# Splitting four GpSimd steps of an attention unit from two instructions each into four

## The chip, the cores and the metric

The kernel runs on one core of a Trainium2 chip. The metric is the device time of one execution in microseconds (us), as the median of several runs. The profile is of one execution; its times are counted from the start of its span.

Engines are called as the profile calls them: PE is TensorE (PEld its weight loads), DVE is VectorE, ACT is ScalarE, POOL is GpSimd, SP is SyncE. [...]

## The reference

The input x holds 32 batches of 256 rows with 256 columns; adj is 256 by 256. Four residual blocks follow one another, each on a normalised x:

```python
x = x + _L0_gnn_ref(_layernorm(x, axis=-1), adj, L0_gnn_weight, L0_gnn_bias)
x = x + _L0_ffn_ref(_layernorm(x, axis=-1), L0_ffn_weight)
x = x + _L1_gnn_ref(_layernorm(x, axis=-1), adj, L1_gnn_Wq, L1_gnn_Wk, L1_gnn_Wv)
x = x + _L1_ffn_ref(_layernorm(x, axis=-1), L1_ffn_W, L1_ffn_b)
```

The second block scales the whole normalised x by 448 over its largest magnitude and rounds it to an 8-bit float with 3 bits of mantissa:

```python
x_scale = FP8_MAX / jnp.maximum(x_amax, 1e-12)
x_fp8 = jnp.clip(x2d * x_scale, -FP8_MAX, FP8_MAX).astype(jnp.float8_e4m3fn)
```

The third is an attention without softmax: the products of queries and keys are multiplied by adj, divided by each row's norm, and applied to the values. The fourth is a small network over eight decoded nibbles that adds marks to 32 columns of the rows that a mask picks.

## The kernel before, in words

x lies in SBUF for the whole run (`x_all`), as 64 tiles of 128 rows by 256 columns; the normalised rows lie in `xn_all`. The work goes in 16 units (`UNITS`) of 4 tiles (`UT`), which are two batches (`UB`) of two tiles (`NT`). A first part computes the first block unit by unit and finds the largest magnitude. A second part, `phase_b(k)`, takes the second and the third block together: for unit k it computes the attention, and for unit k + 3 (`AHEAD`) it prepares the rounded rows of the 8-bit block. A last part computes the network.

Each engine has its own program, written out in the order in which it runs, and the engines are tied by semaphores alone. An instruction that waits holds back everything behind it on its engine. Units 2 to 12 of GpSimd's `phase_b` are a hardware loop, the rest is written out.

The rounding to 8 bits is spread over engines. GpSimd scales the rows into `buf_w` (`scale_up`, L444); DVE takes the exponents into `buf_m` (`take_exponents`, L1275); GpSimd bounds them (`at_least_normal`, L452, "least magic"); DVE adds them to the scaled rows into `buf_t` (`add_magic`, L1423); GpSimd takes the difference into `q_rows` (`rounded`, L461), which TensorE transposes (`turn_q`, L920) for the block's matmuls (L926).

GpSimd's other steps of a unit are these. `low_relations` (L483) computes the low part `rel_low` of the masked relations, four instructions of 256 columns, of which the first and the third wait for ScalarE's `rel_high` (L683); TensorE's `attend` (L997) needs it. `pair_squares` (L475) adds squares in two instructions of 256 columns; `sum_squares` (L1007) needs it. `add_rows` (L469) adds the last normalised rows to x for the output, which SyncE then stores; the last of them, for unit 15, stands among the first steps of the network.

So in `phase_b(k)` GpSimd's order is: `scale_up(k + 3)`, `add_rows(k - 2)`, `at_least_normal(k + 3)`, `low_relations(k)`, `pair_squares(k)`, `rounded(k + 3)`. TensorE's order is: `qk(k)` (L963), `turn_q(k + 2)`, `values(k, 0)` (L973), `ffn(k + 2)` (L926), `relations(k)` (L984), `values(k, 1)`, `turn_x(k + 1)` (L945), `attend(k, 0)`, `attend(k, 1)`, `sum_squares(k)`. Ahead of the phases GpSimd runs `at_least_normal(1)`, `rounded(1)`, `at_least_normal(2)`, `scale_up(3)`, `rounded(2)`, `low_relations(0)`, `at_least_normal(3)`, `pair_squares(0)`, `rounded(3)`.

Of the kernel before, what the change touches and what calls it, by code (L numbers as in the profile page):

```python
# [18 lines left out]
P = 128  # L19
# [37 lines left out]
def adj_ffn_kernel(nc, x, adj, adj_turned, gnn_w, gnn_b, ffn_w, wq, wk, wv_turned, mlp, layers, ge, out):  # L57
# [33 lines left out]
    with ExitStack() as ctx:  # L91
# [85 lines left out]
        def tiles(buf):  # L177
            return buf[:].rearrange("p (t d) -> p t d", d=D)
# [87 lines left out]
        def half(buf, k, b):  # L266
            t = UT * k + NT * b
            return buf[:, bass.ds(t, NT), :] if not isinstance(k, int) else buf[:, t:t + NT, :]

        def half_of(buf, b):  # L270
            return buf[:, b * BW:(b + 1) * BW]

# [130 lines left out]
        def _(pool):  # L403
# [33 lines left out]
            def scale_up(k):  # L437

                if after(k, 4):
                    pool.wait_ge(ss_done, k - 3)  # L440
                else:
                    pool.wait_ge(exponent_ready, k)
                for b in range(UB):
                    ins = pool.tensor_tensor(tiles(buf_w)[:, NT * b:NT * (b + 1)], half(xn_all, k, b),  # L444
                                             fscale_up[:].unsqueeze(1).to_broadcast([P, NT, D]), ALU.mult)
                ins.then_inc(scaled_ready, 1)

            def at_least_normal(k):
                pool.wait_ge(exponent_ready, k + 1)
                stand_alone(pool, "pool")  # L450
                for b in range(UB):
                    ins = pool.tensor_scalar(half_of(buf_m, b), half_of(buf_m, b), MOST_MAGIC, LEAST_MAGIC, ALU.min, ALU.max)  # L452
                ins.then_inc(magic_ready, 1)

            def rounded(k):

                pool.wait_ge(summed_ready, k + 1)
                if after(k, 1):
                    pool.wait_ge(q_turned, k)
                for b in range(UB):  # L460
                    ins = pool.tensor_tensor(q_rows[:, NT * b:NT * (b + 1), :].rearrange("p t d -> p (t d)"),  # L461
                                             half_of(buf_t, b), half_of(buf_m, b), ALU.subtract)
                ins.then_inc(q_ready, 1)

            def add_rows(k):

                pool.wait_ge(ln_rows[3], k + 1)
                for b in range(UB):
                    ins = pool.tensor_tensor(half(x_all, k, b), half(x_all, k, b), half(xn_all, k, b), ALU.add)  # L469
                ins.then_inc(base_ready, 1)  # L470

            def pair_squares(k):
# [1573 lines left out]
```

## Time and profile before

| | us |
|---|---|
| median of 3 runs | 457.64 |
| lowest and highest of them | 457.34 and 457.75 |
| the profiled execution's own time | 457.35 |
| its span | 455.6 |

The 1.75 us between the profiled execution's time and its span lie around the program. The mean granted clock of TensorE over the span is 0.97 of full speed. TensorE is busy for 91% of the span, DVE for 86%, ScalarE for 71%, GpSimd for 58%. These are averages over three parts with different limits; the part that the change touches, from about 143 us to 412 us, has to be read by itself.

### The profile page before, as it was taken

How to read it: one execution, taken by the hardware profiler on the slowest of the kernel's cores; microseconds unless marked ns; L12 is line 12 of the kernel's file. 1: busy time of each engine (PE TensorE's matmuls, PEld its weight loads, DVE VectorE, ACT ScalarE, POOL GpSimd, SP SyncE). 2: the span in 40 equal slices, each digit the busy share in tenths (PEclk: the TensorE clock that was granted, in tenths of full speed). 3: DMA queues.
4: the chain of work that ended last, by engine and by line, in shares of the span. 5: the costliest groups of instructions: out<-in, count | busy, mean ns of one | idle time of the engine just before them, and what ended most of it. 6: DMA issues, size and time to landing. Idle time of an engine off the chain costs nothing.

```text
span 455.6 us, 9547 instructions
## 1 busy us (share of the span) xinstructions
PE 415.1 (91%) x2742; PEld 363.9 (80%) x2742; DVE 391.0 (86%) x1108; ACT 321.9 (71%) x791; POOL 263.9 (58%) x267
## 2 busy tenths in 40 slices
PE   8989999999966989999999999999999999487990
PEld 7878787878865888999999999999999989474540
DVE  4889999999889797899999999999999889886740
ACT  2387878777734367889888898889888987435840
POOL 3424242333201656999999999999999544715105
PEclk9999999999999899999999999999999999879995
DMA  7887000000000000011101110011101111101000
GB/s 250 312 243 221 0 0 0 0 0 0 1 0 1 1 1 3 0 46 46 46 0 46 46 46 20 26 46 46 41 5 46 47 47 46 46 3 50 5 1 12
DMA packets 19509, 20.47 MB, mean 45 GB/s; under 512 B 872, under 2 KB 19360, under 8 KB 19360
## 3 DMA queue, kind: packets, MB, share of 16 engines
q1 hardware_dynamic: 18416, 19.38, 12.9%
q10 hardware_dynamic: 688, 0.66, 0.5%
q0 software_dynamic: 384, 0.19, 0.3%
q8 instruction: 10, 0.16, 0.1%
q14 instruction: 11, 0.09, 0.1%
HBM read 11.74 MB, written 8.49 MB: 44 GB/s over the span
## 4 chain that ended last, share of the span: by engine, by line
PE 59%; DVE 23%; issue 8%; ACT 4%; POOL 3%; DVEq 2%; DMA 1%; SPq 0%; POOLq 0%; ACTq 0%
PE psum L997 9%; PE psum L963 9%; PE psum L973 9%; PE psum L984 9%; DVE stats L1200 5%; DVE amax_u L1345 4%; DVE x_all L1337 4%; PE psum L945 3%; PE psum L926 3%; PE psum L1007 2%; PE psum L858 2%; PE psum L841 2%; PE psum L1088 2%; PE psum L920 2%; PE psum L870 2%
## 5 line engine op out<-in xcount | busy, mean ns | idle before, releaser
L428 POOL TENSOR_TENSOR x_all<-x_all,q_rows 128x1024 f32 (+1 forms) x16 | 37.7, 2354 | 77.9 <-DVE buf_w L1224 39.1
L483 POOL TENSOR_TENSOR rel_low<-buf_r,rel_high 128x256 fp32r<-128x256 f32 x64 | 59.4, 950 | 28.7 <-ACT rel_high L683 27.7
L567 ACT ACTIVATE xn_all<-x_all,nmean (+1 forms) x120 | 59.6, 498 | 6.2 <-ACT nmean L662 2.8
L578 ACT ACTIVATE xn_all<-x_all,shift,rstd (+1 forms) x120 | 62.2, 593 | 2.0 <-DVE shift L1264 1.2
L469 POOL TENSOR_TENSOR x_all<-x_all,xn_all (+1 forms) x32 | 45.9, 1456 | 14.7 <-DVE v_high L1746 12.6
L1200 DVE BATCH_NORM_STATS2 stats<-x_all 128x6 f32 (+1 forms) x128 | 44.6, 408 | 1.7 <-DMA x_all<-in_x 1.2
L461 POOL TENSOR_TENSOR q_rows<-buf_t,buf_m 128x512 bf16<-128x512 f32 x30 | 40.0, 1355 | 9.5 <-DVE buf_t L1423 9.5
L675 ACT CAST qk_t_high<-psum 128x512 fp32r<-128x512 f32 x32 | 18.5, 578 | 20.7 <-PE psum L963 20.7
L655 ACT ACTIVATE buf_n<-x_all,shift,rstd 128x256 f32 (+1 forms) x60 | 32.7, 594 | 0.0
L858 PE MATMUL psum<-adj_t,buf_w 128*128 128x256 f32 x128 | 29.6, 384 | 3.1 <-DVE buf_w L1224 3.1
L858 PE MATMUL psum<-adj_t,buf_n 128*128 128x256 f32 x128 | 29.7, 385 | 1.8 <-DVE buf_n L1224 1.5
L858 PEld LDWEIGHTS psum<-adj_t,buf_w 128*128 128x128 f32 x128 | 23.7, 190 | 8.8 <-issue 5.9
L858 PEld LDWEIGHTS psum<-adj_t,buf_n 128*128 128x128 f32 x128 | 23.7, 190 | 7.4 <-issue 4.5
L1476 DVE TENSOR_TENSOR buf_r<-psum,adj_nat 128x512 f32<-128x512 f32 x32 | 22.1, 691 | 8.2 <-PE psum L984 6.3
L870 PE MATMUL psum<-gnn_w_sb,buf_m 128*128 128x256 f32 x128 | 29.1, 380 | 0.0
L1486 DVE SCALAR_TENSOR_TENSOR x_all<-psum,rstd,x_all 128x256 f32 (+1 forms) x64 | 27.2, 481 | 2.2 <-DVE rstd L1481 2.0
L870 PE MATMUL psum<-gnn_w_sb,buf_t 128*128 128x256 f32 x128 | 29.0, 380 | 0.0
L997 PE MATMUL psum<-v_high,rel_low 128*128 128x256 f32 x128 | 27.1, 293 | 1.0 <-POOL rel_low L483 1.0
L452 POOL TENSOR_SCALAR buf_m<-buf_m 128x512 f32<-128x512 f32 x30 | 17.9, 614 | 17.3 <-DVE buf_m L1275 17.3
L997 PE MATMUL psum<-v_high,rel_high 128*128 128x256 f32 x128 | 27.8, 298 | 0.0
L984 PE MATMUL psum<-qk_t_high,xn_t_high 128*128 128x256 f32 x128 | 27.0, 292 | 0.3 <-DVE qk_t_low L1268 0.3
L870 PEld LDWEIGHTS psum<-gnn_w_sb,buf_t 128*128 128x128 f32 x128 | 24.2, 190 | 3.6 <-DVE x_all L1337 0.4
(229 smaller groups left out, 1266.4 us busy)
## 6 DMA issues: line engine op xcount, KB each, us to landing
out<-x_all SPq DMA_DIRECT2D x16, 512.0 KB, 2.9
x_all<-in_x SPq DMA_DIRECT2D x15, 512.0 KB, 4.3
mlp_sb<-in_mlp SPq DMA_DIRECT2D x1, 1255.5 KB, 8.6
x_all<-in_x SPq DMA_DIRECT2D x2, 256.0 KB, 3.4
adj_t<-in_adj_turned ACTq DMA_DIRECT2D x1, 256.0 KB, 3.4
gnn_w_sb<-in_gnn_w ACTq DMA_DIRECT2D x1, 256.0 KB, 4.4
ffn_w_sb<-in_ffn_w SPq DMA_DIRECT2D x1, 256.0 KB, 7.8
q_t<-in_wv_turned SPq DMA_DIRECT2D x1, 256.0 KB, 8.0
```

Source lines behind the costliest of these rows:

```text
L461: ins = pool.tensor_tensor(q_rows[:, NT * b:NT * (b + 1), :].rearrange("p t d -> p (t d)"), half_of(buf_t, b), half_of(buf_m, b), ALU.subt ...
L469: ins = pool.tensor_tensor(half(x_all, k, b), half(x_all, k, b), half(xn_all, k, b), ALU.add)
L483: ins = pool.tensor_tensor(rel_t[1][:, b, m], rel_32[:, b, m], rel_t[0][:, b, m].bitcast(F32), ALU.subtract)
L567: ins = act.activation(xn_all[:, UT * k + i, :], x_all[:, UT * k + i, :], ACT.Square, bias=nmean[:, i:i + 1], accum_out=squares[:, i:i + 1])
L578: ins = act.activation(xn_all[:, UT * k + i, :], x_all[:, UT * k + i, :], ACT.Identity, scale=rstd[:, n, i:i + 1], bias=shift[:, n, i:i + 1])
L858: mm = pe.matmul(psum[:, Y[b], e * N:(e + 1) * N], xn_a[par][:, b * NT + m, e * P:(e + 1) * P], adj_t[:, m, :], start=m == 0, stop=m == NT ...
L870: mm = pe.matmul(psum[:, G[b], h * D:(h + 1) * D], y_t[par][:, b, e, h * P:(h + 1) * P], gnn_w_sb[:, e, :], start=e == 0, stop=e == DT - 1)
L963: mm = pe.matmul(psum[:, QK[o], :], qk_w[w][:, e, o * P:(o + 1) * P], xn_t[x][:, e].rearrange("p b n -> p (b n)"), start=i == 0, stop=i == ...
L973: mm = pe.matmul(psum[:, VB[b], m * D:(m + 1) * D], xn_t[x][:, e, b, m * P:(m + 1) * P], wv_t[w][:, e, :], start=i == 0, stop=i == len(ste ...
L984: mm = pe.matmul(psum[:, REL[b], m * N:(m + 1) * N], xn_t[x][:, e, b, m * P:(m + 1) * P], qk_t[q][:, e, b, :], start=i == 0, stop=i == len ...
L997: mm = pe.matmul(psum[:, ATT[b], h * D:(h + 1) * D], rel_t[r][:, b, m, h * P:(h + 1) * P], v_sb[v][:, b, m, :], start=i == 0, stop=i == le ...
L1200: ins = dve.bn_stats(stats[:, i], tile_of(x_all, k, i))
```

## The change

Four of GpSimd's steps are written with one instruction for each of the four tiles of a unit (256 columns) in place of one for each of the two batches (512 columns). What is computed, the order of the steps, the waits and the semaphores they raise (by the last instruction of a step) stay as they are. `low_relations` and `pair_squares` are not touched.

```diff
+        def tile_at(k, i):
+            return UT * k + i
+
+        def part_of(buf, i):
+            return buf[:, i * D:(i + 1) * D]
...
-                for b in range(UB):
-                    ins = pool.tensor_tensor(tiles(buf_w)[:, NT * b:NT * (b + 1)], half(xn_all, k, b),
-                                             fscale_up[:].unsqueeze(1).to_broadcast([P, NT, D]), ALU.mult)
+                for i in range(UT):
+                    ins = pool.tensor_tensor(part_of(buf_w, i), xn_all[:, tile_at(k, i), :],
+                                             fscale_up[:].to_broadcast([P, D]), ALU.mult)
...
-                for b in range(UB):
-                    ins = pool.tensor_scalar(half_of(buf_m, b), half_of(buf_m, b), MOST_MAGIC, LEAST_MAGIC, ALU.min, ALU.max)
+                for i in range(UT):
+                    ins = pool.tensor_scalar(part_of(buf_m, i), part_of(buf_m, i), MOST_MAGIC, LEAST_MAGIC, ALU.min, ALU.max)
...
-                for b in range(UB):
-                    ins = pool.tensor_tensor(q_rows[:, NT * b:NT * (b + 1), :].rearrange("p t d -> p (t d)"),
-                                             half_of(buf_t, b), half_of(buf_m, b), ALU.subtract)
+                for i in range(UT):
+                    ins = pool.tensor_tensor(q_rows[:, i, :], part_of(buf_t, i), part_of(buf_m, i), ALU.subtract)
...
-                for b in range(UB):
-                    ins = pool.tensor_tensor(half(x_all, k, b), half(x_all, k, b), half(xn_all, k, b), ALU.add)
+                for i in range(UT):
+                    t = tile_at(k, i)
+                    ins = pool.tensor_tensor(x_all[:, t, :], x_all[:, t, :], xn_all[:, t, :], ALU.add)
```

The instructions of GpSimd in its loop, from the row additions to the bounding of the exponents, before:

```order
L467 REGISTER_ALU
L469 ISA
L469 TENSOR_TENSOR x_all<-x_all,xn_all 128x512
L469 ISA
L469 TENSOR_TENSOR x_all<-x_all,xn_all 128x512
L449 REGISTER_ALU
L452 TENSOR_SCALAR buf_m<-buf_m 128x512 x2
```

and in the changed kernel, at the same place (its line numbers are 6 higher):

```order
L472 REGISTER_ALU
L475 ISA
L475 TENSOR_TENSOR x_all<-x_all,xn_all 128x256
L475 ISA
L475 TENSOR_TENSOR x_all<-x_all,xn_all 128x256
L475 ISA
L475 TENSOR_TENSOR x_all<-x_all,xn_all 128x256
L475 ISA
L475 TENSOR_TENSOR x_all<-x_all,xn_all 128x256
L455 REGISTER_ALU
L458 TENSOR_SCALAR buf_m<-buf_m 128x256 x4
```

Nothing has moved past anything else; each step has twice its instructions at half the width, and where an address depends on the loop's unit, each has a register instruction of the sequencer (ISA) ahead of it.

GpSimd's instructions ahead of the phases, from the first bounding of exponents to the first low relations, before:

```order
L452 TENSOR_SCALAR buf_m<-buf_m 128x512 x2
L461 TENSOR_TENSOR q_rows<-buf_t,buf_m 128x512 x2
L452 TENSOR_SCALAR buf_m<-buf_m 128x512 x2
L444 TENSOR_TENSOR buf_w<-xn_all,fscale_up 128x512 x2
L461 TENSOR_TENSOR q_rows<-buf_t,buf_m 128x512 x2
L483 TENSOR_TENSOR rel_low<-buf_r,rel_high 128x256 x4
```

and in the changed kernel:

```order
L458 TENSOR_SCALAR buf_m<-buf_m 128x256 x4
L467 TENSOR_TENSOR q_rows<-buf_t,buf_m 128x256 x4
L458 TENSOR_SCALAR buf_m<-buf_m 128x256 x4
L450 TENSOR_TENSOR buf_w<-xn_all,fscale_up 128x256 x4
L467 TENSOR_TENSOR q_rows<-buf_t,buf_m 128x256 x4
L489 TENSOR_TENSOR rel_low<-buf_r,rel_high 128x256 x4
```

Here too the order stands, with addresses that are constants. The programs of the other engines are the same row for row.

## Rows read from the trace of the kernel before

**Rows 1.** Windows: stretch, busy us (instructions) of PE, PEld, DVE, ACT, POOL; clock, DMA.
```profile
235.00:250.00 15.00, 15.00 (x119) 13.96 (x118) 13.98 (x36) 12.98 (x32) 14.11 (x15) 1.00 0.10 35
```

**Rows 2.** The chain that ended last: start us, length us, what.
```profile
...
212.06 3.10 PE psum L997 x24
...
227.04 3.09 PE psum L997 x24
```

**Rows 3.** Timeline of GpSimd, one unit of the loop: start, length, instructions, idle before.
```profile
...
202.96 2.03 POOL L444 TENSOR_TENSOR buf_w<-xn_all,fscale_up 128x512 f32<-128x512 f32 x2
204.95 2.99 POOL L469 TENSOR_TENSOR x_all<-x_all,xn_all  x2
207.91 1.20 POOL L452 TENSOR_SCALAR buf_m<-buf_m 128x512 f32<-128x512 f32 x2
209.92 3.96 POOL L483 TENSOR_TENSOR rel_low<-buf_r,rel_high 128x256 fp32r<-128x256 f32 x4 [0.82 <-ACT rel_high L683]
213.85 1.43 POOL L475 TENSOR_TENSOR buf_w<-buf_w 128x256 f32<-128x256 f32 x2
215.24 2.71 POOL L461 TENSOR_TENSOR q_rows<-buf_t,buf_m 128x512 bf16<-128x512 f32 x2
...
```

**Rows 4.** The same timeline in narrow windows, for the later instructions of a step.
```profile
206.19 1.75 POOL L469 TENSOR_TENSOR x_all<-x_all,xn_all  x1
...
208.48 0.62 POOL L452 TENSOR_SCALAR buf_m<-buf_m 128x512 f32<-128x512 f32 x1
...
211.43 2.46 POOL L483 TENSOR_TENSOR rel_low<-buf_r,rel_high 128x256 fp32r<-128x256 f32 x2
213.15 0.74 POOL L483 TENSOR_TENSOR rel_low<-buf_r,rel_high 128x256 fp32r<-128x256 f32 x1
...
214.54 0.73 POOL L475 TENSOR_TENSOR buf_w<-buf_w 128x256 f32<-128x256 f32 x1
...
216.48 1.47 POOL L461 TENSOR_TENSOR q_rows<-buf_t,buf_m 128x512 bf16<-128x512 f32 x1
```

**Rows 5.** Row additions: engine, count, ns least/median/most, first and last start.
```profile
L469 POOL TENSOR_TENSOR x_all<-x_all,xn_all x32: 1262/1293/1762, 189.8 to 410.1; - x22, 128x512 f32<-128x512 f32 x10
L469 POOLq FUSED_REGOPS  x22: 70/77/93, 186.4 to 336.2; - x22
```

**Rows 6.** Timeline of all engines, the same unit: DVE and ScalarE beside GpSimd.
```profile
201.24 0.60 DVE L1497 SCALAR_TENSOR_TENSOR adj_t<-xn_all,iota_down 128x256 f32<-128x256 f32 x1
...
206.10 0.69 DVE L1275 TENSOR_SCALAR buf_m<-buf_w 128x1024 int32<-128x1024 int32 x1
...
210.68 0.70 DVE L1264 TENSOR_TENSOR shift<-nmean,rstd 128x4 f32<-128x4 f32 x1
210.74 0.61 ACT L683 CAST rel_high<-buf_r 128x512 fp32r<-128x512 f32 x1
...
211.31 1.27 DVE L1423 SCALAR_TENSOR_TENSOR buf_t<-xn_all,fscale,buf_m 128x1024 f32<-128x1024 f32 x1
```

**Rows 7.** Timeline of GpSimd: the low relations of unit 2 and of unit 13.
```profile
194.98 3.95 POOL L483 TENSOR_TENSOR rel_low<-buf_r,rel_high 128x256 fp32r<-128x256 f32 x4 [1.04 <-ACT rel_high L683]
...
359.48 2.94 POOL L483 TENSOR_TENSOR rel_low<-buf_r,rel_high 128x256 fp32r<-128x256 f32 x4 [4.37 <-ACT rel_high L683]
```

**Rows 8.** Timeline of all engines ahead of the phases.
```profile
154.86 2.04 POOL L444 TENSOR_TENSOR buf_w<-xn_all,fscale_up 128x512 f32<-128x512 f32 x2
...
156.29 1.69 DVE L1423 SCALAR_TENSOR_TENSOR buf_t<-xn_all,fscale,buf_m 128x1024 f32<-128x1024 f32 x1
...
158.06 2.55 POOL L461 TENSOR_TENSOR q_rows<-buf_t,buf_m 128x512 bf16<-128x512 f32 x2 [1.16 <-DVE buf_t L1423]
...
160.67 0.62 PE L920 MATMUL psum<-ident_bf,q_rows 128*128 128x128 bf16 x8
```

**Rows 9.** Waits of PE: us in total, times, longest us.
```profile
PE psum L920 <- POOL q_rows L461: 1.0, 1, 1.0
```

**Rows 10.** Timeline of all engines among the network's first steps.
```profile
410.45 0.95 DVE L1800 TENSOR_TENSOR gnn_w_sb<-adj_nat 128x6 int32<-128x6 f32 x1
```

## The prediction

> **What bounds the kernel now.** The page's busy shares come first, and they mislead here: they average parts of different kinds, and GpSimd has the least of all. So I read busy time by stretch. In the loop, in 15 us, GpSimd is busy for 14.11 us, DVE for 13.98 and TensorE for all 15.00, at full clock [rows 1]. All three are nearly full, so a little more work on the emptiest of them can make it the fullest.
>
> The chain that ended last runs on TensorE through the loop. Its `attend` piece starts at 212.06 in one unit and at 227.04 in the next: a unit takes 14.98 us [rows 2]. TensorE has no gap in it.
>
> Then GpSimd's own timeline over one unit. It works without a gap from 202.96 to the low relations, where it waits 0.82 us for ScalarE's `rel_high`, and goes on without a gap [rows 3]. That 0.82 us is all the room that it has in a unit. Its work fills 14.98 - 0.82 = 14.16 us.
>
> **What one more instruction costs.** The change adds no column of work, only instructions: two for each of four steps, 8 a unit. I take the cost from starts, as neighbouring instructions overlap in the rows. The 256-wide sums of squares start at 213.85 and 214.54, and the next step at 215.24: 0.70 us each. A 512-wide subtraction starts at 215.24 and its fellow at 216.48: 1.24 us [rows 3, 4]. Two narrow ones for a wide one cost 2 x 0.70 - 1.24 = 0.16 us more. Row additions agree: 204.95 to 206.19 is 1.24 us [rows 3, 4]. No 256-wide one-input bounding or scaling by a column is in the trace. The bounding starts at 207.91 and 208.48, 0.57 us apart; the scaling takes 1.99 us for two, 1.00 each [rows 3, 4]. Bounds from the nearest rows: an instruction whose fixed part is as in the sums costs 0.16; below, nothing, if the fixed part were hidden; above, 0.57 / 2 and 1.00 / 2, if it were half of the wide one. I take 0.15 for both, since the two-input rows at two widths give a fixed part of that size and the engine is the same. Eight instructions: 4 x 0.16 + 4 x 0.15 = 1.24 us a unit.
>
> The length of an instruction in the rows would say more: 0.73 at 256 columns, and 1.26 at least for a 512-wide row addition, give 0.20 each, or 1.6 us a unit [rows 4, 5]. [...] The trace leans to spacing: the starts tile the unit with no remainder.
>
> The addresses that depend on the unit need a sequencer instruction each, 8 a unit in place of 4, at 77 ns; the sequencer's first of them for unit 2 is at 186.4 and the addition at 189.8, so they lie ahead of the work [rows 5]. I cost them at nothing; were they bare, 4 x 0.077 = 0.3 us a unit more.
>
> **What DVE takes from GpSimd.** Some DVE instructions with two SBUF inputs, or a wide one-input one, stall a GpSimd instruction beside them. The third of the low relations starts at 211.43 and the fourth at 213.15, 1.72 us for a 0.70 us instruction, beside DVE's L1423 (211.31 to 212.58): 1.02 us. The second row addition takes 207.91 - 206.19 = 1.72 us for 1.24, beside L1275: 0.48. A second subtraction is 1.47 long against 1.26 for a free one, beside DVE's L1497 (201.24 in the unit ahead): 0.2 [rows 3 to 6]. These 1.7 us are in the 14.16. Each is DVE's length less about 0.2, whatever the width of the instruction that is stalled, so I leave them as they are. One thing goes: the third low relation starts 0.11 us later than its spacing, just behind the end of `rel_high` at 211.35 [rows 4, 6]; a late GpSimd finds it ready. GpSimd's work is then 14.16 - 0.11 + 1.24 = 15.29 us a unit.
>
> **The steady part.** 15.29 is more than 14.98. GpSimd no longer waits for `rel_high`; TensorE waits for `rel_low` in `attend(k, 1)`, with its later work behind it (`sum_squares`, then `qk` of the next unit), so all engines take GpSimd's period: 0.31 us a unit. From the low relations of unit 2 to those of unit 12 there are 10 periods: 3.1 us. Ahead of unit 2's the wait was 1.04 us [rows 7], and 1.24 - 1.04 - 0.11 leaves 0.1. From unit 13 on no rounding is left to prepare: between the low relations of 12 and 13 only 4 instructions are added, against a wait of 4.37 us [rows 7]. The lag built up stays, as TensorE has no room to make it good.
>
> **Ahead of the phases.** `rounded(2)` starts at 158.06 and is 2.55 long; TensorE's turn of it starts at 160.67 [rows 8], right behind. Three steps ahead of it now grow: `rounded(1)` by 0.32 (DVE's exponents wait for it), the bounding by 0.3 and the scaling by 0.3. The scaling would run from 155.5 to 157.8 and now lie beside DVE's L1423, which it met only at its start [rows 8]: up to 1.0 us of stall as above. It ends near 158.8 in place of 156.9; the wait of 1.16 us covers that but for about 0.7. With 0.3 of its own, `rounded(2)` is 1.0 late, and nothing covers it: ScalarE's copy of the turned rows and DVE's additions follow. I take 0.9. `rounded(3)` is waited for too, 1.0 us by TensorE [rows 9]: 0.3 more. Bounds: 0.6 if the stall does not come, 1.5 if both do in full.
>
> **The end.** DVE's L1800 is on the chain to the end. It takes 0.95 us for six elements, which I read as a wait for one of the wide additions of unit 15 beside it [rows 10]. Narrower ones can free it up to 0.4 us sooner or hold the next one of DVE as much. I take 0.
>
> **The sum** is 3.1 + 0.1 + 0.9 + 0.3 = 4.4 us, on the profiled execution's 457.35: 461.8. That execution lies 0.29 below the median of the runs, so I say 461.9.
>
> **The rivals.** *The room holds it; no change.* With 0.82 us of room and 8 instructions, it decides at 0.10 us each, less the 0.11 that goes: 0.12. The spacing of 0.70 and 1.24 speaks against it; for it speaks that only two-input sums show it, and half of the 8 are of kinds that no narrow row shows. If those cost nothing, a unit gains 0.64 and fits; the time is 457.6 to 458.4. Chance 0.09.
>
> *Faster, as DVE is held up for less.* DVE's L1264 takes 0.70 us for four elements, waiting for the end of a GpSimd instruction, and L1800 0.95 for six [rows 6, 10]. If the wide instructions of the four steps are what delays DVE, and GpSimd's own extra cost stays within its room, the places where DVE is on the end chain, ahead of the phases, behind the loop and among the network's steps, gain some 0.3 to 0.5 us each: 457.35 - 1.2, about 456.2. It decides only with less than 0.12 us an instruction. Against it: L1264 waits for a low relation, which the change does not touch, and DVE has room of 1 us in 15 [rows 1]. Chance 0.04. [...]
>
> *Worse: the stalls grow.* With GpSimd never idle, small DVE operations that fell into its gap can stall it, and a later L1423 can hold up more. With 0.2 to 0.5 us a unit on top, or 0.20 us an instruction, ten units give 2 to 5 us more: 464 to 467. Chance 0.20.
>
> *GpSimd's room is used and less than forecast is added*, 0.1 us a unit and 1 us ahead of the phases: 458.9 to 460. Chance 0.12. The forecast, 460 to 463.9, has 0.55.
>
> **How the numbers follow.** About 0.2%, 0.9 us, is what a measurement of this kernel can tell from none. Faster 0.04, within 0.2% 0.09, slower 0.87. The range, 459.0 to 465.6, leaves out the faster and the unchanged and the far end of the worse.
>
> **What would show it.** In the changed profile's loop GpSimd should be busy for the whole of a stretch; its wait for `rel_high` gone in units 3 to 12, its narrow additions 0.70 us apart, its boundings about 0.36; a unit 15.3 us long; TensorE idle ahead of the `rel_low` of `attend`; its wait for `q_rows` of unit 2 about 1 us. I am wrong if GpSimd still waits 0.5 us or more a unit, or if the unit is 14.98 long; of the terms the weakest is the 0.9 ahead of the phases.

## The result, and the profile after

The changed kernel takes 461.88 us (median of 4 runs, 461.49 to 463.56), the kernel before, run beside it, 457.69 us (457.34 to 457.86). The ratio is 1.0097, 95% interval 1.0077 to 1.0116: it is slower by 4.2 us. The profiled execution took 461.49 us, with a span of 459.8; the one of before took 457.35, with 455.6. Line numbers are 6 higher after; L467 is now the rounding, and the row additions are L475.

The same stretch of the loop as in [rows 1], in the changed kernel (PE, PEld, DVE, ACT, POOL):

```profile
235.00:250.00 15.00, 14.97 (x117) 13.79 (x116) 14.44 (x35) 12.80 (x31) 14.95 (x23) 1.00 0.10 35
```

GpSimd has gone from 14.11 to 14.95 us of 15, which is full. DVE, whose program is unchanged, has gone from 13.98 to 14.44. TensorE has lost 0.03.

The chain that ended last, the pieces that answer to [rows 2], and the last of the loop:

```profile
...
197.86 3.17 PE psum L1003 x24
...
213.19 3.10 PE psum L1003 x24
...
228.43 3.10 PE psum L1003 x24
...
350.33 3.10 PE psum L1003 x24
...
```

A unit takes 228.43 - 213.19 = 15.24 us, where it took 14.98 (14.96 on the average of ten). In the kernel before, the pieces of units 2 and 12 start at 197.12 and 346.73. So the changed kernel is 0.74 us behind at unit 2 and 3.60 behind at unit 12: 2.86 us are lost in ten periods.

GpSimd's timeline over one unit, which answers to [rows 3]:

```profile
...
204.08 2.33 POOL L450 TENSOR_TENSOR buf_w<-xn_all,fscale_up 128x256 f32<-128x256 f32 x4
206.36 3.27 POOL L475 TENSOR_TENSOR x_all<-x_all,xn_all  x4
209.61 1.49 POOL L458 TENSOR_SCALAR buf_m<-buf_m 128x256 f32<-128x256 f32 x4
211.06 3.96 POOL L489 TENSOR_TENSOR rel_low<-buf_r,rel_high 128x256 fp32r<-128x256 f32 x4
214.98 1.43 POOL L481 TENSOR_TENSOR buf_w<-buf_w 128x256 f32<-128x256 f32 x2
216.36 3.00 POOL L467 TENSOR_TENSOR q_rows<-buf_t,buf_m 128x256 bf16<-128x256 f32 x4
219.32 2.32 POOL L450 TENSOR_TENSOR buf_w<-xn_all,fscale_up 128x256 f32<-128x256 f32 x4
...
```

The wait for `rel_high` is gone. Starts give each step's length: scaling 2.28 us (it was 1.99), row additions 3.25 (2.96), bounding 1.45 (1.20), rounding 219.32 - 216.36 = 2.96 (2.67). That is 0.29, 0.29, 0.25 and 0.29 more for two instructions each: 1.12 us a unit, 0.14 an instruction. The 1.20 is the rows' length, as a wait follows it; ahead of the phases, where another step follows at once, the wide bounding takes 1.15 us by starts (153.71 to 154.86), so the bounding grows by 0.30 rather than 0.25. The low relations take 3.92, as before.

So far this is the forecast. One thing does not fit: I had TensorE idle ahead of `rel_low` in `attend`. Its `attend` piece is 3.10 long, as before. Where TensorE waits now is in another place, as its list of waits shows (the weight loads' queue; us in total, times, longest):

```profile
PEld psum L979 <- DVE x_all L1492: 2.1, 10, 0.2
PEld psum L926 <- POOL q_rows L467: 1.6, 1, 1.6
```

L979 is `values`, L1492 is DVE's `add_att`: a wait of 0.2 us, ten times, for an engine whose program the change does not touch. The list of before has no such row. (The second row is one wait of 1.6 us, ahead of the phases.) So the question for the experiments was: is the loop longer because GpSimd is full, or for another reason that comes with it?

### The profile page after: what moved, and what is told of

It is laid out like the page before. It is cut to its first block, busy times and chain, and to the rows that moved or that the text cites. A ratio compares the mean times of both kernels' runs of the same rounds, so it can differ in the third digit from the quotient of the medians.

```text
span 459.8 us, 9709 instructions
## 1 busy us (share of the span) xinstructions
PE 417.7 (91%) x2742; PEld 364.5 (79%) x2742; DVE 395.8 (86%) x1108; ACT 322.6 (70%) x791; POOL 281.7 (61%) x385
## 4 chain that ended last, share of the span: by engine, by line
PE 54%; DVE 22%; issue 8%; DMA 6%; POOL 5%; ACT 3%; DVEq 2%; SPq 0%; POOLq 0%; ACTq 0%
PE psum L1003 9%; PE psum L979 9%; PE psum L969 9%; PE psum L990 8%; DMA x_all<-in_x 6%; DVE stats L1206 5%; DVE amax_u L1351 4%; DVE x_all L1343 3%; PE psum L932 3%; PE psum L951 2%; PE psum L1013 2%; POOL q_rows L467 2%; PE psum L1094 2%; PE psum L847 2%; PE psum L926 1%
## 5 line engine op out<-in xcount | busy, mean ns | idle before, releaser
L475 POOL TENSOR_TENSOR x_all<-x_all,xn_all (+1 forms) x64 | 50.4, 818 | 14.4 <-DVE v_high L1752 12.3
L467 POOL TENSOR_TENSOR q_rows<-buf_t,buf_m 128x256 bf16<-128x256 f32 x60 | 44.2, 766 | 7.7 <-DVE buf_t L1429 7.7
L681 ACT CAST qk_t_high<-psum 128x512 fp32r<-128x512 f32 x32 | 18.5, 579 | 20.6 <-PE psum L969 20.6
L458 POOL TENSOR_SCALAR buf_m<-buf_m 128x256 f32<-128x256 f32 x60 | 22.3, 399 | 17.0 <-DVE buf_m L1281 17.0
L450 POOL TENSOR_TENSOR buf_w<-xn_all,fscale_up 128x256 f32<-128x256 f32 x52 | 31.2, 628 | 0.0
L1492 DVE SCALAR_TENSOR_TENSOR x_all<-psum,rstd,x_all 128x256 f32 (+1 forms) x64 | 27.2, 482 | 2.2 <-DVE rstd L1487 2.0
L847 PE MATMUL psum<-ident 128*128 128x128 f32 x164 | 25.9, 330 | 1.9 <-POOL ident L416 1.9
L979 PE MATMUL psum<-wv_t_high,xn_t_high 128*128 128x256 f32 x128 | 27.1, 293 | 0.3
```

What stands on the lines that cost most here:

```text
L467: ins = pool.tensor_tensor(q_rows[:, i, :], part_of(buf_t, i), part_of(buf_m, i), ALU.subtract)
L475: ins = pool.tensor_tensor(x_all[:, t, :], x_all[:, t, :], xn_all[:, t, :], ALU.add)
L979: mm = pe.matmul(psum[:, VB[b], m * D:(m + 1) * D], xn_t[x][:, e, b, m * P:(m + 1) * P], wv_t[w][:, e, :], start=i == 0, stop=i == len(ste ...
```

## What DVE's rows say

DVE's groups from 200 to 335 us, nine units of the loop, by line; the last figure ahead of the second bar is the mean in ns. Before:

```profile
L1423 DVE SCALAR_TENSOR_TENSOR buf_t<-xn_all,fscale,buf_m 128x1024 f32<-128x1024 f32 x9 | 11.5, 1273 | 0.0
L1275 DVE TENSOR_SCALAR buf_m<-buf_w 128x1024 int32<-128x1024 int32 x9 | 6.2, 685 | 0.0
L1497 DVE SCALAR_TENSOR_TENSOR adj_t<-xn_all,iota_down 128x256 f32<-128x256 f32 x9 | 5.4, 605 | 0.0
L1261 DVE SCALAR_TENSOR_TENSOR shift<-mv,rstd 128x4 f32<-128x4 f32 x9 | 4.3, 478 | 0.3
```

and in the changed kernel:

```profile
L1429 DVE SCALAR_TENSOR_TENSOR buf_t<-xn_all,fscale,buf_m 128x1024 f32<-128x1024 f32 x9 | 11.5, 1273 | 0.0
L1281 DVE TENSOR_SCALAR buf_m<-buf_w 128x1024 int32<-128x1024 int32 x9 | 10.0, 1106 | 0.0
L1503 DVE SCALAR_TENSOR_TENSOR adj_t<-xn_all,iota_down 128x256 f32<-128x256 f32 x9 | 6.7, 747 | 0.0
L1267 DVE SCALAR_TENSOR_TENSOR shift<-mv,rstd 128x4 f32<-128x4 f32 x9 | 5.6, 624 | 0.3
```

The hits (L1497, now L1503) are a comparison of 256 columns for the fourth block; the shift (L1261, now L1267) is a term of the normalisation, four elements a partition. They are 0.14 and 0.15 us longer, the exponents 0.42. All of them have GpSimd beside them: the hits and the shift its rounding, the exponents its scaling and row additions. Here are the rows of one unit before, out of the timeline of all engines, with the rounding that starts at 215.24 [rows 3]:

```profile
216.19 0.61 DVE L1497 SCALAR_TENSOR_TENSOR adj_t<-xn_all,iota_down 128x256 f32<-128x256 f32 x1
...
217.49 0.48 DVE L1261 SCALAR_TENSOR_TENSOR shift<-mv,rstd 128x4 f32<-128x4 f32 x1
...
217.91 2.04 POOL L444 TENSOR_TENSOR buf_w<-xn_all,fscale_up 128x512 f32<-128x512 f32 x2
...
218.24 0.49 DVE L1486 SCALAR_TENSOR_TENSOR x_all<-psum,rstd,x_all 128x256 f32 x1 [0.18 <-DVE rstd L1481]
...
218.83 0.62 PE L920 MATMUL psum<-ident_bf,q_rows 128*128 128x128 bf16 x8
...
219.26 0.48 PE L973 MATMUL psum<-wv_t_high,xn_t_high 128*128 128x256 f32 x2
```

Of these, the ones that carry the reading, in the changed kernel, with its rounding from 216.36:

```profile
217.32 0.74 DVE L1503 SCALAR_TENSOR_TENSOR adj_t<-xn_all,iota_down 128x256 f32<-128x256 f32 x1
...
218.76 0.62 DVE L1267 SCALAR_TENSOR_TENSOR shift<-mv,rstd 128x4 f32<-128x4 f32 x1
...
219.65 0.48 DVE L1492 SCALAR_TENSOR_TENSOR x_all<-psum,rstd,x_all 128x256 f32 x1 [0.18 <-DVE rstd L1487]
...
219.95 0.62 PE L926 MATMUL psum<-ident_bf,q_rows 128*128 128x128 bf16 x8
...
220.60 0.50 PE L979 MATMUL psum<-wv_t_high,xn_t_high 128*128 128x256 f32 x2
```

The shift ends at 217.97 before and at 219.38 after; GpSimd's rounding gives way to its scaling at 217.91 and at 219.32. Both times the shift ends 0.06 us behind the end of the GpSimd step. Behind it come a reciprocal and `add_att` (0.33 us behind the step's end both times), and TensorE's `values`, which needs `add_att`. In the kernel before it did not have to wait for it: `values` starts 0.43 us behind the start of the turn ahead of it (218.83 to 219.26), as it does where nothing is late (217.82 to 218.25 in wide_low, below). In the changed kernel that is 0.65 us (219.95 to 220.60), 0.22 of it the wait. The rounded rows themselves are not what TensorE waits for: they are ready at 219.32, and the turn that reads them starts at 219.95, right behind `qk`. The hits end in the same way behind a piece's end: before, GpSimd's second piece begins at 216.48 [rows 4] and they end 0.32 later; after, its third begins at 217.74 and they end 0.32 later.

That gives a second theory. The unit's length is a ring of waits: `rel_high` lets GpSimd's low relations begin, then come the sums of squares, the rounding, DVE's shift held up to its end, `add_att`, TensorE's `values`, the 8-bit block's matmuls and `relations`, DVE's masking of them, and at last the next `rel_high`. A step that lies in the ring lengthens the unit by what it grows, less the little that the ring had to spare, whether or not GpSimd has idle time. A step outside it (scaling, row additions, bounding) costs nothing while the idle time lasts. I call this the ring theory, and the forecast's own the sum theory.

## Experiments

Each kernel ran on one chip with runs of the kernel before beside it. Units are lengths from one start of the low relations to the next.

**loop_only and ahead_only** split the change by place: narrow steps from `scale_up(4)` on, or only up to unit 3 and in what is written out ahead of it. In each of the four steps:

```diff
-                for i in range(UT):
+                if not (isinstance(k, int) and k <= 3):
+                    for i in range(UT):
...
+                else:
+                    for b in range(UB):
```

> Four instructions a step only from scale_up(4) on; the steps ahead of the phases, for units 1 to 3, stay with two. Theory A (GpSimd has no room left in the loop and sets its period): a unit of 15.24 us as in the changed kernel, ten of them 2.8 us more than before, and none of the 1.15 us ahead of the phases: about 460.5. Rival B (the narrow instructions hold up DVE, and DVE's late steps set TensorE's period): the same time here, it cannot be told apart by this run. Rival C (the whole loss comes from ahead of the phases or from the clock): 457.6 to 459.

> Four instructions a step only ahead of the phases and for units 1 to 3; from unit 4 on each step keeps two. If the terms add up, this is the other part of the loss: 0.85 us up to TensorE's turn of unit 2 and 0.3 for unit 3, with a unit of 14.96 us in the loop: 1.15 us more than before, 458.3 to 458.8. Rival: the stall by DVE ahead of the phases falls either way whatever the width, and the time is that of before within 0.2%.

loop_only took 460.91 us against 457.12 (ratio 1.0093, 1.0067 to 1.0120), with a unit of 15.26. ahead_only took 458.47 against 457.15 (1.0030, 1.0019 to 1.0041), with a unit of 14.96. So 3.8 us come from the loop and what follows, and 1.3 from ahead of the phases. The two add up to 5.1, a little over the 4.2 of the whole; their intervals cover the difference.

**less_pair** gives GpSimd in the changed kernel some of its time back: the sums of squares are cut to two columns, so that the kernel leaves most of the halves out of its row norms and its output is not the reference's (ScalarE's squares get a bias with it, so that no norm is zero).

```diff
-                    pool.tensor_tensor(rel_sq[:, b, 0], rel_sq[:, b, 0], rel_sq[:, b, 1], ALU.add).then_inc(sq_paired, 1)
+                    pool.tensor_tensor(rel_sq[:, b, 0, 0:2], rel_sq[:, b, 0, 0:2], rel_sq[:, b, 1, 0:2], ALU.add).then_inc(sq_paired, 1)
```

> The changed kernel, with GpSimd's additions of squares cut from 256 columns to 2, so that most of the halves are left out of the row norms (ScalarE's squares get a bias of 1e-5, so that no norm is zero). This gives GpSimd back 2 x 0.5 = 1.0 us a unit, more than the 0.28 that it is over, and touches no instruction of the four steps and none of DVE. Theory A: GpSimd waits again, some 0.7 us a unit, a unit takes 14.96 us or a little less, and of the loss only the 1.15 us ahead of the phases stays: about 458.9. Rival B: DVE's exponents stay at 1.1 us in place of 0.7, the unit stays at 15.24 us and the time at about 461.9.

457.42 us against 457.12 (1.0009, 0.9996 to 1.0022), unit 14.90. No loss is left, 1.5 us less than I had expected. Its trace has the loss ahead of the phases still, 1.15 us: TensorE's turn of unit 3 starts 31.07 us behind the first bounding, against 29.92 in the kernel before. Ten units of 14.90 give 0.6 of it back. That the loop's loss is gone bears out the sum theory, but not it alone: the sums of squares stand in the ring too, so that both theories expect it.

**eights** writes each of the four steps in eight instructions of 128 columns.

```diff
-                for i in range(UT):
-                    ins = pool.tensor_tensor(q_rows[:, i, :], part_of(buf_t, i), part_of(buf_m, i), ALU.subtract)
+                for i in range(2 * UT):
+                    c = slice(P * i, P * (i + 1))
+                    ins = pool.tensor_tensor(q_rows[:].rearrange("p t d -> p (t d)")[:, c], buf_t[:, c], buf_m[:, c], ALU.subtract)
```

> Eight instructions a step (128 columns each) in place of two: 24 more a unit than before. Theory A: GpSimd's work is 14.14 + 24 x 0.14 = 17.5 us a unit, which becomes the period: 2.5 us more for ten units and 2.5 for unit 2 (less its 1.0 of room), unit 1 too, and about 3 us ahead of the phases: about 486 to 490. Rival B: DVE is held up for less with each halving of the width, so the time stays below that of the changed kernel, 458 to 462.

504.05 us against 457.12 (1.103, 1.0996 to 1.1064), with 18.5 us a unit: 47 us slower where I had expected 29 to 33, as GpSimd does not only work more. Its timeline:

```profile
225.11 3.37 POOL L470 TENSOR_TENSOR q_rows<-buf_t,buf_m 128x128 bf16<-128x128 f32 x8 [1.16 <-DVE buf_t L1432]
229.98 2.91 POOL L451 TENSOR_TENSOR buf_w<-xn_all,fscale_up 128x128 f32<-128x128 f32 x8 [1.50 <-PE psum L1016]
232.85 3.83 POOL L478 TENSOR_TENSOR x_all<-x_all,xn_all  x8
236.66 2.09 POOL L460 TENSOR_SCALAR buf_m<-buf_m 128x128 f32<-128x128 f32 x8
```

The row additions are 236.66 - 232.85 = 3.81 us apart in place of 3.25, and the bounding 2.06 in place of 1.45: again 0.14 to 0.15 an instruction. On top of it GpSimd waits in many units, here 1.16 and 1.50 us. The first wait is for DVE's L1432, which had itself waited 1.68 us for GpSimd's bounding and then took 5.06 us (219.97 to 225.03, beside GpSimd's low relations and sums of squares), where it takes 1.27 in the kernel before. The second, for TensorE's `sum_squares`, stands ahead of the scaling and holds back the row additions behind it as well: the last of ScalarE's rows that they could need (L587) were done at 223.42, and the additions start at 232.85. TensorE's clock fell too: the granted clock is 0.86 from 260 to 320 us and 0.91 from 320 to 380, where the kernel before has 1.00 in both. From 260 to 263 it is 0.50, and TensorE is busy for 0.81 us of those 3. The price of one instruction held; the waits, which a late GpSimd brings on itself, and the clock were not in my sum. How the rest divides between them I have not measured.

**scale_least** has only the scaling and the bounding narrow, which lie outside the ring; **round_add**, later, only the other two.

> Only the scaling and the bounding of exponents in four instructions each; rounding and row additions keep two. 4 more instructions a unit, 0.57 us, less than the room of 0.82. Theory A: a unit of 14.96 us as before, GpSimd still waits about 0.25 us for rel_high; of the terms only 0.5 us ahead of the phases: 458.1. Rival B: if narrow instructions as such delay DVE, half of the steady loss, 1.4 us: 459.6.

458.13 us against 457.12 (1.0020, 1.0009 to 1.0031), unit 14.96. The same stretch as above:

```profile
235.00:250.00 15.00, 15.00 (x119) 13.95 (x118) 14.25 (x36) 12.97 (x33) 14.68 (x19) 1.00 0.10 35
```

GpSimd's 14.68 has eaten most of the room and the unit has not grown. Both theories expect that. DVE's exponents are 0.97 us long here, against 0.69 in the kernel before, and cost the unit nothing.

**wide_low and wide_low_narrow** make the low relations of a batch one instruction of 512 columns, the first in the kernel before and the second in the changed one.

```diff
-                    for m in range(NT):
-                        ins = pool.tensor_tensor(rel_t[1][:, b, m], rel_32[:, b, m], rel_t[0][:, b, m].bitcast(F32),
-                                                 ALU.subtract)
+                    ins = pool.tensor_tensor(rel_t[1][:, b], rel_32[:, b], rel_t[0][:, b].bitcast(F32), ALU.subtract)
```

> The kernel before, with the low relations of each batch in one instruction of 512 columns. GpSimd's work falls by 0.32 us a unit, and its room grows to 1.1 us. Theory A alone: no change, 457.1. But the low relations end some 0.16 us sooner behind rel_high, and TensorE's attend piece takes 3.09 us in the loop against 2.88 where nothing is late: if that is a wait for rel_low, up to 0.15 us a unit for 13 units comes back: 455.5.

> The changed kernel, with the low relations of each batch in one instruction of 512 columns in place of two of 256; the result is the same. Theory A (only the sum of GpSimd's work counts): 8 x 0.14 more and 2 x 0.16 less is 0.8 us more than before, just inside the room of 0.82: a unit of 14.96 us, and 1.15 us from ahead of the phases: about 458.8. Rival B (narrow instructions hold up DVE's chain): 15.2 us a unit, about 461.5.

wide_low took 454.24 us against 457.15 (0.9938, 0.9924 to 0.9951): faster than the kernel before, and by more than the 1.65 us that I had expected at most. wide_low_narrow took 458.62 (1.0032, 1.0020 to 1.0044), unit 14.97. The sum theory had expected 14.96 there; but 14.68 (wide_low's unit) and the 0.29 of the narrow rounding give 14.97 too. In wide_low TensorE's `attend` (L1001 there) shows what the kernel before had been paying:

```profile
...
211.35 2.87 PE psum L1001 x24
226.03 2.87 PE psum L1001 x24
...
```

14.68 us a unit, and 2.87 long where it was 3.10. In the kernel before, GpSimd waited 0.82 us a unit and TensorE had no gap, and yet the unit was 0.3 us longer than TensorE's own work. Two rows of its `attend(k, 1)` show where:

```profile
213.64 0.39 PE L997 MATMUL psum<-v_low,rel_high 128*128 128x256 f32 x2
213.94 0.51 PE L997 MATMUL psum<-v_high,rel_low 128*128 128x256 f32 x2
```

Matmul pairs of this stage that wait for nothing start 0.24 us apart (209.09, 209.33, 209.57 and 209.81 in the kernel before). Here the first to need the second batch's `rel_low` starts at 213.94, just behind the end of the low relations at 213.88 (209.92 + 3.96, [rows 3]). The delays around it come to 0.23 us, and another 0.07 lie behind the sums of squares (`sum_squares` to `qk`: 215.00 to 215.92, against 214.06 to 214.91 in wide_low). So GpSimd's low relations already set the unit's length, by a ring with fewer stations: `relations`, `rel_high`, low relations, `attend`, and TensorE's own program up to the next `relations`. The rounding is not in that one. The ring through the rounding was 0.06 to 0.07 us short of it, and the narrow rounding made it the longer. Either ring speaks against the room on which the forecast rests.

**ones** writes each of the four steps as one instruction of 1024 columns, in the kernel before.

```diff
-                for b in range(UB):
-                    ins = pool.tensor_tensor(q_rows[:, NT * b:NT * (b + 1), :].rearrange("p t d -> p (t d)"),
-                                             half_of(buf_t, b), half_of(buf_m, b), ALU.subtract)
+                ins = pool.tensor_tensor(q_rows[:].rearrange("p t d -> p (t d)"), buf_t[:], buf_m[:], ALU.subtract)
```

> The change run the other way: each of the four steps in one instruction of 1024 columns, 4 fewer a unit than before. Theory A: GpSimd's work falls by 0.56 us a unit, which is room that nobody needs: a unit of 14.96 us as before; ahead of the phases 0.1 to 0.5 us less: 456.6 to 457.1. Rival B (the width decides how long DVE is held up): DVE's small operations wait for instructions of 2.3 us, its chain falls behind, and the time grows by 1 us or more.

477.50 us against 457.15 (1.0441, 1.0426 to 1.0456), unit 16.62: far slower, though GpSimd has less to do and is busy for only 11.41 us of 15. The timeline of DVE and GpSimd says why (the rows of the one, then of the other):

```profile
216.85 1.71 DVE L1498 SCALAR_TENSOR_TENSOR adj_t<-xn_all,iota_down 128x256 f32<-128x256 f32 x1
...
219.25 1.08 DVE L1262 SCALAR_TENSOR_TENSOR shift<-mv,rstd 128x4 f32<-128x4 f32 x1
...
215.89 2.39 POOL L464 TENSOR_TENSOR q_rows<-buf_t,buf_m 128x1024 bf16<-128x1024 f32 x1
218.24 2.08 POOL L449 TENSOR_TENSOR buf_w<-xn_all,fscale_up 128x1024 f32<-128x1024 f32 x1
220.28 2.36 POOL L470 TENSOR_TENSOR x_all<-x_all,xn_all  x1
```

The hits end at 218.56, 0.32 us behind the end of the rounding at 218.24. The shift, four elements wide, ends at 220.33, 0.05 us behind the end of the scaling at 220.28. In these rows both operations are held by the instruction of GpSimd that is running, to its end. In eights, where GpSimd is idle from 228.48 to 229.98, the same two (L1506 at 228.63, L1270 at 229.75) take 0.43 and 0.17 us. With one instruction a step DVE is held through the rest of the rounding and then through nearly half of the scaling. Both operations read two inputs from SBUF. `add_att` has one of its inputs in PSUM, and takes 0.48 us beside the row additions of `ones` (220.60), as it does in the kernel before. By what GpSimd's instruction holds them, no run here shows.

**best and best_least** put wide low relations together with wide steps up to unit 3, where `ones` had the steps done sooner (0.5 and 0.65 us by TensorE's turns), and narrow row additions for unit 15; best_least has the loop's bounding in one instruction as well.

> What the runs so far point to: each step of GpSimd ahead of the phases in one instruction of 1024 columns (in the run with 1024 columns everywhere the rounding of unit 2 came 0.5 us sooner and that of unit 3 0.65 us), two of 512 in the loop, one of 512 a batch for the low relations, and the additions of unit 15 in four, so that DVE's steps beside them wait less. The loop's gain of 0.28 us a unit stays as in the run with wide low relations alone: 2.9 us under before. With 0.65 and up to 0.4 more: 453.2 to 453.7 where before is 457.15.

> The same with the bounding of exponents in one instruction of 1024 columns in the loop too. It takes 0.14 us of GpSimd's work away, which has room by now. No two-input DVE instruction stands beside the bounding in the loop, so nothing should be held up: the same time as without it, within 0.2%. If width held DVE up wherever it is, 1 us or more longer.

454.21 and 454.50 us against 457.43 (0.9932, 0.9919 to 0.9944, and 0.9931, 0.9918 to 0.9943). No gain over wide_low can be told, and best's 454.21 lies above the 453.2 to 453.7 that I had expected. In its trace TensorE's turns of units 2 and 3 start 16.69 and 29.77 us behind the first bounding, against 16.66 and 29.92 in the kernel before: the half microsecond that `ones` had there did not come. Wide low relations are the whole of it: 3 us faster than the kernel before and 7 faster than the changed one.

**round_add** was to halve the loss, by the sum theory.

```diff
-                for i in range(UT):
-                    ins = pool.tensor_scalar(part_of(buf_m, i), part_of(buf_m, i), MOST_MAGIC, LEAST_MAGIC, ALU.min, ALU.max)
+                for b in range(UB):
+                    ins = pool.tensor_scalar(half_of(buf_m, b), half_of(buf_m, b), MOST_MAGIC, LEAST_MAGIC, ALU.min, ALU.max)
```

(and the scaling likewise)

> The other half of the change: only rounding and row additions in four instructions each, 4 more a unit, 0.56 us against the room of 0.82. The sum rule has it that a unit stays at 14.96 us, GpSimd still waits about 0.26 us, and about 0.6 to 0.9 us are lost ahead of the phases: 457.8 to 458.1 where before is 457.15. If it were the kind of step and not the sum that counts, this half would have the whole 2.8 us of the loop, as the other half had none: 460.5.

461.07 us against 457.43 (1.0080, 1.0066 to 1.0095), unit 15.21. GpSimd still waits 0.50 us a unit for `rel_high`, is busy 14.44 us of 15, and yet nearly the whole loss is there. The sum theory, as the account of this loss, falls with it.

**round_only** leaves only the rounding narrow. It tells the ring from the row additions, which in round_add hold DVE's exponents.

> Only the rounding step is narrow, in the loop and ahead of it; scaling, bounding and row additions stay in two instructions. The ring theory (the unit's length is set by a ring of waits that runs through GpSimd's rounding step, DVE's small two-input operations beside it, TensorE's values and ScalarE's rel_high) expects nearly the whole loss of the loop from these two instructions alone, though GpSimd keeps idle time: they lengthen the step by 0.29 us, so a unit of 15.15 to 15.24 us in place of 14.96, 2.0 to 2.8 us in the loop, and 0.4 to 0.7 us ahead of the phases: 459.9 to 461.0 where the kernel before takes about 457.3; GpSimd still waits 0.3 to 0.7 us a unit for rel_high; DVE's hits beside the rounding 0.75 us long in place of 0.605, its shift 0.62 in place of 0.48; low relations, scaling and row additions spaced as before. The theory of GpSimd's work as a sum (the first one) expects 0.3 us of its 0.82 us of room to be used and a unit of 14.96: 457.7 to 458.1. A third theory, that the narrow row additions did the loss of the kernel with rounding and row additions narrow, by holding DVE's exponents, expects the same 457.7 to 458.1, exponents at 0.69 us.

461.42 us against 457.41 (1.0087, 1.0072 to 1.0101), unit 15.20. GpSimd's timeline:

```profile
209.60 3.94 POOL L488 TENSOR_TENSOR rel_low<-buf_r,rel_high 128x256 fp32r<-128x256 f32 x4 [0.79 <-ACT rel_high L688]
213.52 1.43 POOL L480 TENSOR_TENSOR buf_w<-buf_w 128x256 f32<-128x256 f32 x2
214.91 2.99 POOL L467 TENSOR_TENSOR q_rows<-buf_t,buf_m 128x256 bf16<-128x256 f32 x4
217.86 2.04 POOL L450 TENSOR_TENSOR buf_w<-xn_all,fscale_up 128x512 f32<-128x512 f32 x2
```

GpSimd's wait is as long as before, 0.79 us against 0.82, the exponents are back at 0.685 us, and the unit is 0.22 longer. Two instructions of the eight, in the step on which DVE's shift ends, do it. The median lies 0.4 us above what I had expected; this kernel's profiled execution took 459.93, the least of its five. In that profile ten units cost 2.5 us. It also reaches the first bounding at 142.88 us, where the trace of the kernel before has 144.01, a lead of 1.1 us that the edit has no part in; without it the profiled executions would be 3.7 us apart, near the 4.0 of the medians.

**The ring, leg by leg.** The legs of any closed way around a unit add up to its length, so the sum proves nothing; what tells is which leg changes from kernel to kernel. For one unit near 210 us, from starts in each timeline: (1) low relations to sums of squares, (2) to rounding, (3) to DVE's first `add_att`, (4) to TensorE's `values`, (5) to the next low relations.

| kernel | 1 | 2 | 3 | 4 | 5 | unit |
|---|---|---|---|---|---|---|
| before | 3.93 | 1.39 | 3.00 | 1.02 | 5.64 | 14.98 |
| scale_least | 3.92 | 1.38 | 3.01 | 1.01 | 5.64 | 14.96 |
| round_only | 3.92 | 1.39 | 3.28 | 0.96 | 5.65 | 15.20 |
| round_add | 3.91 | 1.39 | 3.29 | 0.95 | 5.67 | 15.21 |
| changed | 3.92 | 1.38 | 3.29 | 0.95 | 5.70 | 15.24 |
| wide_low | 3.63 | 1.39 | 3.00 | 1.01 | 5.65 | 14.68 |
| wide_low_narrow | 3.63 | 1.39 | 3.31 | 0.95 | 5.69 | 14.97 |
| less_pair | 3.80 | 0.53 | 3.87 | 0.95 | 5.75 | 14.90 |
| ones | 3.92 | 1.38 | 4.71 | 0.95 | 5.66 | 16.62 |

Leg 3 is the rounding step plus 0.33 us. With the rounding narrow and the sums of squares whole, it grows by 0.28 to 0.31, 0.06 of which leg 4 gives back: that is what the ring had to spare. With the rounding as it was, it stays at 3.00, but for `ones`, where the scaling holds the shift. Leg 1 is 0.3 shorter with wide low relations. In less_pair the rounding starts 0.85 us sooner and ends at 217.28, before the shift begins. The shift is then held by the scaling's first piece, which ends near 217.85, so that only 0.34 us shows in the unit. Its rows of DVE, then of GpSimd:

```profile
217.41 0.50 DVE L1267 SCALAR_TENSOR_TENSOR shift<-mv,rstd 128x4 f32<-128x4 f32 x1
...
217.28 2.33 POOL L450 TENSOR_TENSOR buf_w<-xn_all,fscale_up 128x256 f32<-128x256 f32 x4
```

In the changed kernel leg 5 is 0.05 us longer than in round_only. There GpSimd's full timeline does bite: its steps add up to 15.24, and its low relations start 0.11 us behind the end of `rel_high`, against 0.07 in the kernel before. It is a second bound that stands 0.04 us above the ring.

## Why the prediction came out as it did

The forecast was 461.9 and the result 461.88. The number was right and so were most of its terms; the step that explains the largest of them failed, and that the sum came out so near is luck.

*The price of an instruction.* I took 0.16 for two-input steps and 0.15 for the others, from starts in the trace; measured 0.14 to 0.15 for all of them (the scaling by 0.29 for two, the bounding by 0.30, its starts taken ahead of the phases). By lengths it would have been 0.20. Spacing gives the price here, and length does not: a narrow row addition is 0.74 us long and 0.70 from the next (206.36 to 207.06).

*The addresses.* They cost nothing, as forecast. The row additions of the changed kernel, and below them the address instructions of GpSimd's sequencer (POOLq), with count, ns least/median/most, first and last start:

```profile
L475 POOL TENSOR_TENSOR x_all<-x_all,xn_all x64: 717/736/1197, 191.1 to 414.8; - x44, 128x256 f32<-128x256 f32 x20
L475 POOLq FUSED_REGOPS  x44: 64/69/93, 187.4 to 340.1; - x44
```

The sequencer's first stands at 187.4 us and the first addition at 191.1, and GpSimd's steps follow each other without a gap, 15.24 us by starts in a unit of 15.24, with eight addresses a unit.

*What DVE takes from GpSimd.* Unchanged, as forecast. But I had counted the stalls in one direction only. I priced what DVE takes from GpSimd and left out what GpSimd takes from DVE in the rounding, because DVE "has room of 1 us in 15". That room is an average; the shift and `add_att` behind it had 0.06 us. The 0.11 us ahead of the third low relation, which I said would go, did not: the step still takes 3.92. "DVE's length less about 0.2" also misreads its third case, where 0.60 us of L1497 cost GpSimd 0.2, which is DVE's length less 0.4; nothing in the sum hangs on it.

*The steady part.* Forecast 0.31 us a unit and 3.1 in all, measured 0.26 to 0.29 a unit and 2.86 in all. The step "GpSimd no longer waits for `rel_high`; TensorE waits for `rel_low` in `attend(k, 1)` ... so all engines take GpSimd's period" is the one that failed. What TensorE waits for anew is DVE, in `values`; its wait in `attend(k, 1)` was there before and is no longer than it was. round_only has the lengthened unit with 0.79 us of GpSimd's room unused. The sum gave the right size because it happened to stand 0.04 us from the other bound: 1.12 us of work less 0.82 of room is 0.30, and two instructions in the ring cost 0.29, less 0.06 that it had to spare. The premise under it, that a unit's 14.98 us were TensorE's own work, was wrong as well: wide_low shows 14.68.

*Ahead of the phases.* Forecast 0.9 and 0.3. After, the timeline of GpSimd, then of DVE:

```profile
153.60 1.49 POOL L458 TENSOR_SCALAR buf_m<-buf_m 128x256 f32<-128x256 f32 x4 [0.99 <-DVE buf_m L1281]
155.06 3.31 POOL L450 TENSOR_TENSOR buf_w<-xn_all,fscale_up 128x256 f32<-128x256 f32 x4
158.33 2.80 POOL L467 TENSOR_TENSOR q_rows<-buf_t,buf_m 128x256 bf16<-128x256 f32 x4
...
155.38 1.38 DVE L1429 SCALAR_TENSOR_TENSOR buf_t<-xn_all,fscale,buf_m 128x1024 f32<-128x1024 f32 x1
```

The scaling takes 3.27 us in place of the 2.3 of the loop, with DVE's L1429 all beside it: the stall of 1.0 came as forecast, and the wait that stood ahead of `rounded(2)` is gone. This execution was 0.39 us ahead of the one of before at the first bounding. TensorE's turn of unit 2 comes at 161.19 (160.73 before) and that of unit 3 at 174.69 (173.93): 0.85 us for the first and 0.30 more for the second. ahead_only has the two alone at 1.3 us.

*The end.* I took 0 for it. Two things moved there and cancelled but for 0.3 us. In the changed kernel's chain, and in its timeline of DVE:

```profile
405.95 7.14 PE psum L847 x44
...
415.04 0.49 DVE L1806 TENSOR_TENSOR gnn_w_sb<-adj_nat 128x6 int32<-128x6 f32 x1
```

DVE's L1806 is 0.46 us shorter than in [rows 10], a little past the 0.4 of the bounds. It ends at 415.53, GpSimd's additions at 415.51; in the kernel before, L1800 ends at 411.40 and the additions at 411.38. TensorE's 44 matmuls of L847 took 7.14 us, and 6.36 before. The granted clock is the reason. In both kernels TensorE does nothing for 7.36 us ahead (up to 400.73 before, 404.57 after) and starts again at a clock of 0.50 (400 to 403, 404 to 407). Before, the clock was 0.72 already from 403 to 406, and TensorE ran 22 matmuls in these 3 us; in the changed kernel it was still 0.50 from 407 to 410, with 16 matmuls, and then 0.97 from 410 to 413, with 29. In the other kernels the same matmuls took 6.27 to 7.60 us: 7.54 in ahead_only, whose instructions in this part are those of the kernel before, and 6.41 in round_add and eights, which have narrow ones. So the width of GpSimd's instructions does not decide it. What else does is open.

All of it, by the two profiled executions: 0.74 us up to unit 2, 2.86 from there to unit 12, 0.23 more to unit 13, then 0.78 and -0.46 at the end: 4.15, against 461.49 - 457.35 = 4.14.

*The rivals.* "No change" fell on the price of an instruction; and by round_only room alone would not have saved it. "Faster, as DVE is held up for less" rests on what turned out to decide, DVE held by GpSimd, but with the wrong sign. Two pieces in place of one do let the hits go sooner (0.61 us long in the kernel before, 1.71 in ones), four do not (0.75 in the changed kernel), and the shift ends 0.06 us behind the last piece, where only the step's end counts. "Worse" did not come: the low relations (3.92 us by starts) and DVE's L1429 (1273 ns) are as long as before, so the stalls have not grown. Only with eight instructions a step does a late GpSimd bring new waits on itself (1.16 and 1.50 us in the unit shown).

## What to carry to other kernels

Idle time of an engine is not room: round_only left 0.79 us of it and lengthened the unit by 0.24. Before counting it as such, follow one unit around from wait to wait until the way closes, and look for a leg that has time to spare. If none has, each step in the ring costs its full growth, as the rounding's 0.29 us did between wide_low and wide_low_narrow; a step outside it cost nothing here as long as the engine was not full (scale_least, busy 14.68 us of 15). There can be more than one ring: here two lay within 0.07 us of each other, and a third bound, the full engine, 0.04 above. And where GpSimd works beside small DVE operations with two SBUF inputs, choose its instruction width for the moment at which the DVE operation comes: both a longer step (+0.24 us a unit in round_only) and a wider instruction (+1.7 in ones) can hold it.

## What I had not expected of the hardware

- A DVE operation of four elements (L1261), which takes 0.48 us in the kernel before, takes 0.62 or 1.08 us by where GpSimd's instruction ends. It ended 0.05 to 0.06 us behind that end in before, changed, round_only and ones, the hits 0.31 to 0.32 us behind it.
- One GpSimd instruction of 1024 columns held them for so long (1.71 us for the hits, 1.08 for the shift) that a kernel with less GpSimd work was 4.4% slower.
- GpSimd's two-input spacing is 0.69 to 0.70 us at 256 columns, 1.24 at 512, and 2.35 at 1024 (215.89 to 218.24 in ones): 0.13 to 0.16 us an instruction and 2.1 to 2.2 ns a column, worked out from these three.
